# Queries for the relative scores: repeated by DMA instead of by TensorE, with the projections earlier in the order

**Profiler page.** One profiled execution on the slowest core, in us unless ns is written; L12 is line 12 of the kernel. 1 busy time (PEld: TensorE's weight loads), 2 busy tenths in 40 slices (PEclk: granted clock), 3 DMA queues, 4 the chain that ended last, 5 costly groups with the idle time before them and its releaser, 6 DMA issues. The chain is left out here.

```text
span 2386.9 us, 60590 instructions
## 1 busy us (share of the span) xinstructions
PE 2036.6 (85%) x23048; PEld 1646.1 (69%) x23048; DVE 1269.3 (53%) x3165; ACT 766.1 (32%) x1997; POOL 917.1 (38%) x1325
## 2 busy tenths in 40 slices
PE   4699999999524899999959999999999963778992
PEld 3588888888313688888848888888888852335661
DVE  5367777777568222222215566566656647443444
ACT  0134443433200222222214444444444421113551
POOL 5133333333100677777632222222222211672444
PEclk9689999999655899999979999999999986888996
DMA  8200000000304776766611111111110132222335
GB/s 173 66 18 23 25 26 26 26 26 22 86 0 145 223 197 194 197 196 182 190 18 28 29 34 33 29 27 33 33 29 27 32 99 49 72 72 79 101 96 230
DMA packets 120191, 190.24 MB, mean 80 GB/s; under 512 B 19230, under 2 KB 103436, under 8 KB 113229
## 3 DMA queue, kind: packets, MB, share of 16 engines
q0 software_dynamic: 35136, 100.92, 15.5%
q1 hardware_dynamic: 83406, 86.92, 12.6%
q10 hardware_dynamic: 1536, 0.89, 0.1%
HBM read 137.48 MB, written 60.12 MB: 83 GB/s over the span
## 5 line engine op out<-in xcount | busy, mean ns | idle before, releaser
L944 ACT ACTIVATE a_ex<-a_p_s,a_ntop 128x164 f32<-128x164 f32 (+1 forms) x512 | 168.6, 395 | 373.2 <-DVE a_ntop L868 373.2
L868 DVE TENSOR_REDUCE a_ntop<-a_p_s 128x3 f32<-128x492 f32 x192 | 116.5, 607 | 261.2 <-PE a_p_s L1035 212.7
L1965 ACT ACTIVATE s_hid<-s_p_h,s_w 128x256 f32<-128x256 f32 x288 | 113.0, 475 | 299.4 <-PE s_p_h L1995 299.3
L347 DVE TENSOR_TENSOR a_outer<-a_p_e,a_v0x 128x984 f32<-128x984 f32 x128 | 151.4, 1183 | 95.2 <-ACT a_v0x L432 59.0
L2006 PE MATMUL s_p_y<-s_w,s_hid 128*128 128x192 f32 x1152 | 201.5, 328 | 0.0
L2006 PEld LDWEIGHTS s_p_y<-s_w,s_hid 128*128 128x128 f32 x1152 | 185.4, 190 | 8.3 <-issue 7.9
L1025 PE MATMUL a_p_s<-a_qk,a_qh_a 128*32 128x164 f32 x2688 | 181.0, 308 | 0.0
L1025 PE MATMUL a_p_s<-a_qk,a_qh_b 128*32 128x164 f32 x1344 | 179.7, 306 | 0.0
L1922 DVE COPY s_xt<-s_p_x 128x512 f32<-128x512 f32 x48 | 33.2, 692 | 253.7 <-PE s_p_x L1976 253.7
L1901 POOL DMA_INDIRECT h<-s_y,s_at x96 | 152.4, 1588 | 22.8 <-issue 21.9
L1009 PE MATMUL a_p_t<-a_ident,a_ex 128*84 128x128 f32 (+1 forms) x1024 | 148.4, 278 | 2.5 <-DVE a_ex_t L859 1.5
(11 more groups left out here) (340 smaller groups left out, 4521.2 us busy)
## 6 DMA issues: line engine op xcount, KB each, us to landing
slots<-in_a_pad SPq DMA_DIRECT2D x32, 272.8 KB, 3.1
s_x<-slots SPq DMA_DIRECT2D x45, 194.0 KB
a_hb<-h SPq DMA_DIRECT2D x128, 63.0 KB
a_hres<-h SPq DMA_DIRECT2D x128, 63.0 KB
s_back<-picked SPq DMA_DIRECT2D x12, 576.0 KB, 8.2
f_h<-h SPq DMA_DIRECT2D x8, 768.0 KB, 9.4
rows<-f_rows SPq DMA_DIRECT2D x1, 4100.0 KB
h<-a_hnew SPq DMA_DIRECT2D x64, 63.0 KB
```

The lines of the kernel that those rows point to most:

```text
L347: nc.vector.tensor_tensor(outer[r % 2][:], p_e[:, :, 0:2 * T].rearrange("p m (a t) -> p m a t", a=2), v0x[r % 2][:].unsqueeze(2).broadcast ...
L868: nc.vector.tensor_reduce(ntop[0:rows, QG * k:QG * k + n], p_s[0:rows, k % 2, 0:n * T].rearrange("p (i t) -> p i t", i=n), AX, ALU.max, ne ...
L944: a = nc.scalar.activation(ex[k % 3][0:rows, sl, :], p_s[0:rows, k % 2, sl * T:(sl + 1) * T], ACT.Exp, bias=ntop[0:rows, at:at + 1])
L1965: nc.scalar.activation(hidden(ch, k)[:], sums(ch, k), ACT.Gelu_apprx_tanh, bias=w[s][:, B1 + k:B1 + k + 1]).then_inc(gelu_done, 1)
```

**Timings so far.**

- median of three runs: 2399.81 us (2388.67 to 2604.24)
- the profiled execution: time, span: 2388.75 us, 2386.9 us
- PE busy over the span: 2036.6 us (85%)
- DVE busy: 1269.3 us (53%)
- ACT busy: 766.1 us (32%)
- POOL busy: 917.1 us (38%)
- moved by DMA: 190.24 MB, mean 80 GB/s

**Reference program.**

```python
q, k, v = heads(x @ Wq + bq), heads(x @ Wk + bk), heads(x @ Wv + bv)
rel = rel_emb[clip(pos[:, None] - pos[None, :], -32, 32) + 32]
scores = einsum('bhqd,bhkd->bhqk', q, k) + einsum('bhqd,qkd->bhqk', q, rel)
attn = softmax(scores / 4)
h = h + (attn @ v) @ Wo + bo
```

**Change tried.** The 0/1 matrix and its matmuls go. The projected queries are stored to a small scratch in memory, (16, 12 x 168) floats, and loaded from there with eight repeats into `q_rep` (128 partitions, 1.03 MB). VectorE multiplies from `q_rep`. To have the queries earlier, the transposes of the normalised input move to the end of the sample before, the projections from behind the second group to behind the first, and ScalarE copies queries and keys in two parts. Statistics, normalising and the three block multiplies get new places on VectorE.

```diff
@@ sync engine @@
+            def repeat_queries(b, p):
+
+                sp.wait_ge(qk_copied, 6 * b + 2)
+                by_head = q_rows.rearrange("j (h t) -> h j t", h=NH)
+                sp.dma_start(by_head[0:8], qk[p][:, 0, :]).then_inc(q_stored, 16)
+                sp.dma_start(by_head[8:NH], qk[p][0:64, 1, :]).then_inc(q_stored, 16)
+                sp.wait_ge(q_stored, 32 * b + 32)
+                sp.dma_start(q_rep[:].rearrange("p h t -> p (h t)"),
+                             q_rows.unsqueeze(0).broadcast_to([8, HS, NH * TP])).then_inc(q_rep_in, 16)
...
-            staged(sp, main, {0: [(load, 2), (residual, -2), (store, -2), (clear, 0)]})
+            staged(sp, main, {0: [(load, 2), (residual, -2), (repeat_queries, 1), (store, -2), (clear, 0)]})
...
@@ vector engine @@
                 def part(b, p):
-                    dve.wait_ge(spread_done, 3 * b + i + 1)
                     if i == 0:
+                        dve.wait_ge(q_rep_in, 16 * b + 16)
                         wait_reuse(dve, scores_done, NGR * (b - 1))
                     nc.vector.tensor_tensor(q_block[p][:, :, 4 * i:4 * i + 4, :].rearrange("p n h q -> p h n q"),
-                                            p_heads[:, :, 0:TP].rearrange("p h (n q) -> p h n q", q=QB),
+                                            q_rep[:, 4 * i:4 * i + 4, :].rearrange("p h (n q) -> p h n q", q=QB),
...
             staged(dve, main, {
                 (0, 1): [(copy_turned(4), -1), (divide, -2)],
                 (1, 1): [(copy_turned(5), -1), (values, 0)],
-                (2, 1): [(copy_turned(0), 0)],
-                (3, 1): [(block_queries(0), 1), (copy_turned(1), 0), (residual, -2)],
-                (4, 1): [(block_queries(1), 1), (copy_turned(2), 0), (statistics, 2)],
-                (5, 0): [(block_queries(2), 1)],
-                (5, 1): [(copy_turned(3), 0), (normalise, 2), (turn_sums, -1)]})
+                (2, 1): [(copy_turned(0), 0), (statistics, 2)],
+                (3, 1): [(copy_turned(1), 0), (residual, -2)],
+                (4, 1): [(copy_turned(2), 0), (normalise, 2), (block_queries(0), 1)],
+                (5, 0): [(block_queries(1), 1)],
+                (5, 1): [(copy_turned(3), 0), (block_queries(2), 1), (turn_sums, -1)]})
...
@@ scalar engine @@
-            def copy_qk(b, p):
+            def copy_q(b, p):
                 act.wait_ge(qk_done, b + 1)
                 wait_reuse(act, scores_done, NGR * (b - 1))
+                wait_reuse(act, q_block_ready, 3 * b)
                 for o in range(2):
                     nc.scalar.activation(qk[p][:, o, 0:T], p_q[:, 0, o * T:(o + 1) * T], ACT.Identity,
                                          bias=bq[:, o:o + 1], scale=SCALE).then_inc(qk_copied, 1)
+
+            def copy_k(b, p):
...
-            staged(act, main, {0: [(copy_turned(4), -1), (copy_xt, 1)], 1: [(copy_turned(5), -1), (copy_qk, 1)],
+            staged(act, main, {0: [(copy_turned(4), -1), (copy_q, 1)], 1: [(copy_turned(5), -1), (copy_k, 1)],
                                2: [(copy_turned(0), 0)], 3: [(copy_turned(1), 0)], 4: [(copy_turned(2), 0)],
-                               5: [(copy_turned(3), 0)]})
+                               5: [(copy_turned(3), 0), (copy_xt, 2)]})
...
@@ tensor engine @@
-                wait_reuse(pe, q_block_ready, 3 * b)
+                wait_reuse(pe, qk_copied, 6 * b)
...
-            def spread_queries(i):
-
-                def part(b, p):
-                    if i == 0:
-                        pe.wait_ge(qk_copied, 6 * b + 6)
-                    else:
-                        pe.wait_ge(q_block_ready, 3 * b + i)
-                    for odd in range(2):
-                        for k in range(2):
-                            h = (4 * i + 2 * k + odd) % 8
-                            rows = slice(h // 2 * 32, h // 2 * 32 + 32)
-                            mm = nc.tensor.matmul(p_heads[:, 2 * k + odd, 0:TP], spread[rows, h, :],
-                                                  qk[p][rows, i // 2, :], start=True, stop=True,
-                                                  tile_position=(h // 2 * 32, 0))
-                    mm.then_inc(spread_done, 1)
-                return part
...
             staged(pe, main, {
-                (0, 1): [(turn(4), -1), (turn_in, 1), (project_values, 0)],
-                (1, 1): [(turn(5), -1), (project_in, 1)],
+                (0, 1): [(turn(4), -1), (project_in, 1), (project_values, 0)],
+                (1, 1): [(turn(5), -1)],
                 (2, 1): [(turn(0), 0), (project_out, -2)],
-                (3, 1): [(spread_queries(0), 1), (turn(1), 0), (context, -1)],
-                (4, 1): [(spread_queries(1), 1), (turn(2), 0)],
-                (5, 0): [(spread_queries(2), 1)],
-                (5, 1): [(turn(3), 0)]}, lead=4)
+                (3, 1): [(turn(1), 0), (context, -1)],
+                (4, 1): [(turn(2), 0)],
+                (5, 1): [(turn(3), 0), (turn_in, 2)]}, lead=4)
```

More of the change, by code:

```diff
@@ L622, in attention1_consts @@
     bo = sb("bo", [TR, D])
-    spread = sb("spread", [128, 8, 128])
     query_mask = sb("query_mask", [128, TP])
@@ L629, in attention1_consts @@
               (bv[:], c["bv"].broadcast_to([TR, D])), (bo[:], c["bo"].broadcast_to([TR, D])),
-              (spread[:], c["spread"]), (query_mask[:], c["query_mask"]), (head_mask[:], c["head_mask"]),
+              (query_mask[:], c["query_mask"]), (head_mask[:], c["head_mask"]),
               (rel[:], c["rel"])]
-    return consts, {"ident": ident, "wqk": wqk, "wv": wv, "wo": wo, "bq": bq, "bk": bk, "far_k": far_k, "far_q": far_q, "bv": bv, "bo": bo, "spread": spread, "query_mask": query_mask, "head_mask": head_mask, "rel": rel}
+    return consts, {"ident": ident, "wqk": wqk, "wv": wv, "wo": wo, "bq": bq, "bk": bk, "far_k": far_k, "far_q": far_q, "bv": bv, "bo": bo, "query_mask": query_mask, "head_mask": head_mask, "rel": rel}
 @stage
@@ L649, in sem @@
             return nc.alloc_semaphore(name="a1_" + name)
-        ident, wqk, wv, wo, bq, bk, far_k, far_q, bv, bo, spread, query_mask, head_mask, rel = (k[n] for n in (
-            "ident", "wqk", "wv", "wo", "bq", "bk", "far_k", "far_q", "bv", "bo", "spread", "query_mask", "head_mask", "rel"))
+        ident, wqk, wv, wo, bq, bk, far_k, far_q, bv, bo, query_mask, head_mask, rel = (k[n] for n in (
+            "ident", "wqk", "wv", "wo", "bq", "bk", "far_k", "far_q", "bv", "bo", "query_mask", "head_mask", "rel"))
         bkf = sb("bkf", [128, 2, 2])
@@ L668, in build_attention1 @@
         qh_b = [sb(f"qh_b{p}", [128, NQ, HQ, QB]) for p in range(2)]
+        q_rep = sb("q_rep", [128, NH, TP])
         q_block = [sb(f"q_block{p}", [128, NQ, NH, QB]) for p in range(2)]
@@ L689, in build_attention1 @@
         p_ct = p_c[:, 0:NQUAD * TP]
-        p_heads = p_q[:].rearrange("p k (h t) -> p (k h) t", h=2)
+        q_rows = nc.dram_tensor("a1_q_rows", (HS, NH * TP), F32, kind="Internal").ap()
         cleared = sem("cleared")
@@ L705, in build_attention1 @@
         q_heads_ready = sem("q_heads_ready")
-        spread_done = sem("spread_done")
+        q_stored = sem("q_stored")
+        q_rep_in = sem("q_rep_in")
         q_block_ready = sem("q_block_ready")
@@ L2730, in layout @@
     c["a1_bo"] = x["L1_attn_bo"][None]
-    c["a1_spread"] = (col[:, None, None] == np.arange(8)[None, :, None] * HS + col[None, None, :] % HS).astype(f32)
     c["a1_query_mask"] = (col[:, None] // HS == np.arange(TP) % QB).astype(f32)
```

**Estimate beforehand.** TensorE bounds the time, but VectorE's late multiplies bound the stretch before the next relative scores: 1.2 - 0.85 = 0.35 us, at best 0.5, a sample, 11 to 16 us in all; from about 2390 to 2378 us, range 2325 to 2405.

**After the run.** The kernel now needs 2.0% more time.

The kernel became slower: 2442.23 us (median of 10 runs, 2427.34 to 2453.29) against 2394.53 us of the kernel before in the same series (10 runs, 2380.03 to 2404.33 and one of 2604.24), a ratio of 1.020 with a 95% interval of 1.0163 to 1.0238. That is 48 us more, where 11 to 16 less had been forecast. The profiled execution has a span of 2432.0 us against 2386.9.

A forecast was written before the change was run, and what follows sets the result against it.

The forecast's parts named there:

- I expect it to fit: Copy of the queries, 1 MB a sample: fits into some 13 us between the projected queries and the first multiply.
- The prediction's own bound by the rate of a 272.8 KB transfer: Copy of the queries: 272.8 KB take 3.1 us to land, so 1 MB takes 12, with the store in front 15.
- The pessimistic case: The copy does not fit; VectorE and TensorE wait 2 us a sample, 2440 us; slower by over 2% had chance 0.12.
- TensorE's 2.3 us a sample: Three batches of matmuls repeating the queries, 0.77 us each; 74 us over 32 samples were TensorE still the limit all round.
- The stretch from the end of the fifth scores to the next relative scores: VectorE's chain with the late multiplies needs 5.4 us where TensorE takes 4.56: grows by 0.85 us a sample.
- the rest of the sample: Outside the stretch TensorE loses one batch (0.77 us) and the input transposes (0.4), 1.2 us a sample.
- The reason given: Block multiplies all late on VectorE, behind the fifth maximum; next relative scores need the third; three multiplies take 2.4 us.

**Why the prediction was wrong.**

**The main cause of the measured outcome is that the copied queries arrive too late.** With the store and the load of the queries left out and the multiplies where the change puts them (reading a constant), the kernel took 2383 us instead of 2442; before the change it takes 2393. So the rest of the change gains 10 us and the copy costs 59. It is the lateness and not the traffic: with the copy running as before and only the third multiply waiting for it, the kernel took 2393 us and the middle of the stage was as fast as without the copy. The traces divide the 59: 21 us at the start of the stage (82.0 against 61.1 us to the first sample's sums), 31 in 28 samples (22.38 against 21.27 us each), 4.5 at the end; the remaining 2 lie within the noise.

**The step that failed: "I expect it to fit".** The prediction gave the copy 13 us between the projected queries and the first multiply, and put its wait at nothing. The copy needs more: in the trace of the kernel after ScalarE starts on the queries at 1405.12, the load is issued at 1408.92, and the multiply starts at 1420.44, 15.3 us in all, having waited 0.77. The prediction's own bound by the rate of a 272.8 KB transfer had said 15, and it was set aside without a row to show for it. The pessimistic case (2 us late each sample, 2440 us) matched the total to 2 us, but by luck: VectorE waits 0.86 us a sample for the copy (20.6 us in 24), the period grows by 1.12 through it, and the rest is lost at the start. Of the 1.12 us, 0.16 come from TensorE's clock: granted 1.2 instead of 2.4 GHz for some 3 us at three places, after TensorE had stood idle, which no period shows before the change or without the copy.

**What the prediction did not look at: the start of the stage.** The forecast put it at nothing and multiplied a gain by 32 samples. In the middle the copy runs beside 15 us of other work; for the first samples there is hardly any. The first relative scores stand at 1263.08 in a stage that began at 1231.15, with VectorE idle for 8.67 us before the first multiply and for 4.17 before the second sample's. With these waits TensorE's granted clock came up later and fell again (0.76 from 1250 to 1300 us, where it was 0.95); how much of the 21 us is the clock wasn't separated. When only the third multiply had to wait for the copy, the wait in the middle was gone (21.27 us a sample) but the start still took 77.5 us. A latency that is hidden in each turn of a pipeline is still paid while it fills.

**Why the load is slow.** It begins with a loop over 8 repeats. While it runs, 0.55 of the 16 DMA engines are busy and 127 GB/s move; with the same bytes, descriptor length and waits, but the 16 dimensions as outer loop, all of them are busy, 251 GB/s move, and the kernel takes 2388 us instead of 2442. With a quarter of the bytes and an outer loop of 2 the share was 0.11 at the end of the load, and the first multiply still came 7.6 us after its issue (6.8 with all the bytes and 16, 11.3 with 8). The Trainium skill, page DMA: Bandwidth & Descriptors, section Rules for kernel authors, states this case: a leading zero-stride broadcast of c copies confines a DMA to at most c engines. By that rule 8 of 16 would work, half the rate; the trace agrees (0.55 and 127 against 1.03 and 251).

**What was right.** That little of TensorE's 2.3 us a sample would be gained: 0.46 us, against 0.35 to 0.5 forecast, once the copy was out of the way. In part two errors cancel. The stretch from the end of the fifth scores to the next relative scores was to grow by 0.85 us, from 4.56 to 5.4, and grew by 0.53, to 5.09; the rest of the sample was to give back 1.2 us and gave back 0.99. The reason given, three multiplies in a row on VectorE in front of those scores, carries 0.88 of the 1.84 us that were not gained: with the multiplies back at their old places and no copy the period was 20.39 us instead of 21.27. Two further costs were missed. In that kernel too TensorE waits 0.96 us for ScalarE's copy out of PSUM before the transpose behind the sixth group; that this is because no matmuls stand between any more is read from the order and was not tested. And moving the projections alone, with TensorE still repeating the queries, made the period 0.29 us longer. The two may overlap, so they don't simply add up.

**What to carry to other kernels.**

Work taken from a full engine is worth only what the next chain leaves: here 2.3 us of matmuls a sample became 0.46, because VectorE's multiplies and, as it seems, ScalarE's copies were right behind. When data goes round through memory, add up issue, store, issue and load against the time from producer to consumer with measured rates of the same pattern, and count it again for the samples that fill the pipeline, where nothing hides it. Look at the outer loop of a replicating DMA: if it is the loop over the copies, reorder the rows of the tile so that a longer one comes first. Here that removed the loss but made no gain: 2388 us against 2390 before the change.

**What the runs showed of the hardware.**

- A load of 1008 KB moved at 127 GB/s with an outer loop of 8 (share of the 16 DMA engines 0.55) and at 251 GB/s with one of 16 (share 1.03), bytes and waits equal; both windows hold a little other traffic.
- 1 MB a sample beside the work (86 GB/s instead of 32, 1320 to 1870 us) cost no time: the period was 21.27 us with it and without it.
- A VectorE multiply of 128x672 took 851 ns with its source in SBUF and 845 with it in PSUM (the mask in SBUF both times).
- The store of the queries and the wait for it took 3.1 us from its issue to that of the load (1405.84 to 1408.92), for 84 and 42 KB.
- TensorE's granted clock fell to 1.2 GHz for some 3 us at three places in the middle of the stage when TensorE had to wait for the late copy, and stayed at 2.4 GHz there before the change and without the copy.
